# Seven dummy matmuls ahead of TensorE's first waits for the layer 0 weights

**Trace summary.** The page is one execution under the profiler, slowest core; times in us unless marked ns, Lnnn a source line. Parts: engine busy times, 40 slices in busy tenths (PEclk is TensorE's granted clock), DMA queues, the critical chain, the costliest instruction groups (busy, mean ns, idle before and its releaser), DMA issues.

```text
span 96.6 us, 1068 instructions; the slowest of 8 cores (95.1 to 96.6 us)
## 1 busy us (share of the span) xinstructions
PE 91.0 (94%) x330; PEld 62.3 (65%) x330; DVE 82.6 (85%) x71; ACT 59.2 (61%) x75; POOL 76.6 (79%) x42
## 2 busy tenths in 40 slices
PE   6997898999999999999999999999999999999960
PEld 6941455465467468587887558766855788788730
DVE  3489179869999999999999999999979999999311
ACT  2420086905996482849499598699678779655030
POOL 0013559951969999999999999999999999978910
PEclk9999999999999999999999999999999999999999
DMA  2989999999999968999987874993984000000000
GB/s 44 193 204 262 246 233 261 271 281 202 240 236 227 211 178 202 204 205 232 221 193 110 170 165 81 234 210 75 129 200 78 0 3 0 0 0 0 7 0 14
DMA packets 5442, 14.54 MB, mean 151 GB/s; under 512 B 997, under 2 KB 1341, under 8 KB 4813
## 3 DMA queue, kind: packets, MB, share of 16 engines
q1 hardware_dynamic: 5176, 14.41, 66.6%
q10 hardware_dynamic: 261, 0.07, 0.4%
HBM read 12.34 MB, written 0.05 MB: 128 GB/s over the span
## 4 chain that ended last, share of the span: by engine, by line
PE 86%; DMA 7%; SPq 2%; DVE 1%; POOL 1%; issue 1%; ACT 1%
PE acc_a L709 18%; PE banks L728 9%; PE banks L720 9%; PE banks L722 9%; PE acc_b L709 7%; DMA h_copies<-w_dram 7%; PE acc_a L720 6%; PE acc_a L722 6%; PE acc_a L728 6%; PE acc_b L728 3%; PE acc_b L722 3%; PE acc_b L720 3%; PE banks L709 2%; PE banks L672 2%; PE banks L743 1%; DVE y L518 1%
## 5 line engine op out<-in xcount | busy, mean ns | idle before, releaser
L410 POOL TENSOR_TENSOR prod_lo<-prod,prod_hi 128x1024 fp32r<-128x1024 f32 (+2 forms) x29 | 65.6, 2299 | 4.4 <-ACT prod_hi L484 4.2
L595 DVE TENSOR_TENSOR prod<-banks,x_copies 128x1024 f32<-128x1024 f32 (+1 forms) x24 | 36.0, 1527 | 1.9 <-issue 0.9
L484 ACT CAST prod_hi<-prod 128x1024 fp32r<-128x1024 f32 (+2 forms) x29 | 28.6, 1003 | 13.4 <-DVE prod L595 13.0
L709 PE MATMUL acc_a<-prod,w 128*128 128x512 f32 (+1 forms) x44 | 21.0, 598 | 1.3 <-POOL w L396 1.2
L720 PE MATMUL banks<-prod_hi,w_hi 128*128 128x512 f32 x38 | 15.8, 417 | 0.0
L722 PE MATMUL banks<-prod_hi,w_lo 128*128 128x512 f32 x38 | 15.0, 395 | 0.0
L709 PEld LDWEIGHTS acc_a<-prod,w 128*128 128x128 f32 (+1 forms) x44 | 8.0, 189 | 9.4 <-issue 5.7
L604 DVE TENSOR_TENSOR prod_lo<-banks,prod_hi 128x1024 fp32r<-128x1024 f32 (+2 forms) x11 | 12.9, 1169 | 0.0
L484 ACT CAST prod_hi<-banks 128x1024 fp32r<-128x1024 f32 (+2 forms) x11 | 10.7, 972 | 2.8 <-DVE banks L595 2.7
L728 PE MATMUL banks<-prod_lo,w_hi 128*128 128x512 f32 x38 | 11.9, 395 | 0.0
L720 PE MATMUL acc_a<-prod_hi,w_hi 128*128 128x512 f32 (+1 forms) x25 | 11.6, 462 | 0.3 <-issue 0.3
(11 more groups left out here) (58 smaller groups left out, 100.8 us busy)
## 6 DMA issues: line engine op xcount, KB each, us to landing
x_copies<-x_dram SPq DMA_DIRECT2D x3, 1024.0 KB, 13.5
h_copies<-h SPq DMA_DIRECT2D x8, 256.0 KB, 5.8
x_rot<-rot_dram SPq DMA_DIRECT2D x2, 960.0 KB, 14.8
x_rot<-rot_dram SPq DMA_DIRECT2D x2, 720.0 KB, 12.3
x_copies<-x_dram SPq DMA_DIRECT2D x2, 512.0 KB, 12.7
x_copies<-x_dram SPq DMA_DIRECT2D x4, 256.0 KB, 13.5
x_thrice<-thrice_dram SPq DMA_DIRECT2D x4, 240.0 KB, 12.0
w<-w_dram SPq DMA_DIRECT2D x2, 384.0 KB, 14.7
```

What stands on the lines that cost most here:

```text
L410: nc.gpsimd.tensor_tensor(prod_lo[:rows, lo, :nt, :], prod[:rows, 2 * p:2 * p + nt, :], prod_hi[:rows, hi, :nt, :].bitcast(f32), ALU.subtr ...
L484: nc.scalar.copy(prod_hi[:rows, hi, :nt, :], of[:rows, :nt, :]).then_inc(hi_ready, 1)
L595: nc.vector.tensor_tensor(to, first, second, ALU.mult).then_inc(prod_ready, len(group))
L709: last = nc.tensor.matmul(acc, w[:rows, t, :], prod[:rows, p + e, :], start=first and e == 0, stop=final and e == nt - 1)
```

**Timings so far.**

| what | before |
| --- | --- |
| time, median of 3 runs | 98.5 us (98.19 to 99.37) |
| the profiled execution's own time | 98.46 us |
| its span, slowest core (core 2) | 96.6 us |
| spans of the 8 cores | 95.1 to 96.6 us |
| TensorE matmuls busy | 91.0 us (94%) |
| VectorE, GpSimd, ScalarE busy | 82.6, 76.6, 59.2 us |
| granted TensorE clock, mean of a core | 0.994 to 1.0 |
| idle of TensorE before L709 into acc_a, ended by GpSimd's sum of the weights | 1.2 us in 2 waits, longest 0.9 us |

**Reference program.**

```
h0 = relu(einsum('bid,bjd,ijs->bsd', x, x, W0) + b0)            # x: (512, 40, 32), W0: (40, 40, 128)
next_hidden, direct0 = h0[:, :64, :], h0[:, 64:, :]
direct1 = relu(einsum('bid,bjd,ijs->bsd', x, next_hidden, W1) + b1)   # W1: (40, 64, 128)
y = sum(concatenate([direct0, direct1], axis=1), axis=-1)
```

**Change tried.** Seven matmuls are added that multiply the first chunk of `x_cut` by its own first 128 columns (float32r, 512 columns) into `acc_b`, which layer 0's second chunk later starts afresh. Two stand ahead of the first tile of pair 0, one ahead of its second tile, two ahead of pair 1 and two ahead of pair 3, each time in front of the waits. Waits for the weight pieces are placed behind the dummy matmuls of their pair; pair 0 keeps its own waits per tile.

```diff
+FILL_FIRST, FILL_SECOND, FILL_CUT = (2, 1), 2, 2
...
                 tiles = [(e, t + (T0 if pair.layer else 0)) for e, t in enumerate(pair.tiles)]
+                if g == 1:
+                    fill(FILL_SECOND)
                 for i, (a, e) in enumerate(W0_PIECES):
-                    if pair.layer == 0 and c == 0 and a <= pair.tiles[0 if g == 0 else -1] < e:
+                    if pair.layer == 0 and c == 0 and g and a <= pair.tiles[-1] < e:
                         pe.wait_ge(w0_summed, i + 1)
...
                     for e, t in tiles:
                         if g == 0:
+                            fill(FILL_FIRST[e])
                             pe.wait_ge(prod_ready if e else first_tile_ready, 1)
                             pe.wait_ge(w0_summed, e + 1)
...
                 else:
+                    if g == PAIRS0 - 1:
+                        fill(FILL_CUT)
                     if pair.layer == 0 and c < START:
                         pe.wait_ge(w0_lo_ready, 1)
...
+            def fill(count):
+
+                for _ in range(count):
+                    nc.tensor.matmul(acc_b[:], x_cut[:, 0, :S0], x_cut[:, 0, :], start=True, stop=True)
```

**After the run.** The kernel now needs 12.5% more time.

The changed kernel takes 110.86 us (110.54 to 111.33, six executions) against 98.53 us for the kernel before (median of six). The ratio is 1.125, with a 95% interval of 1.117 to 1.132: 12.3 us slower. One of the six executions of the kernel before took 109.09 us; its clocks are not on record.

The account below looks back on a forecast made before the run. Where the change acts, the kernel was taken to wait for layer 0's weights and their GpSimd sum. Seven dummies add 1.6 us, mostly hidden in waits, leaving +0.0 to +0.2 us on core 2: 98.6 us, between 97.8 and 99.3 us.

Parts of the forecast that it names:

- What the dummies could buy is the clock, and there is nothing to win back: Start of the kernel: granted clock already 1.00 in the emptiest stretch, TensorE busy a quarter of the time; gain nothing.
- the sum: Whole kernel, core 2: the added matmuls less the waits that hide them, +0.0 to +0.2 us.
- the chances: Whole kernel: 0.05 for faster by over 2%, 0.92 for within 2%, 0.03 for slower by over 2%.
- Seven dummies of 0.23 us each, 1.6 us in all: TensorE at pairs 0, 1 and 3: added float32r matmuls, each 0.23 us by a like one's pitch, 1.6 us together.
- The two ahead of pair 1 fit in its pause: TensorE before pair 1: two dummies take 0.46 us and fit in the 0.88 us of slack.
- pair 3 comes 0.2 us later: TensorE ahead of pair 3: two dummies take 0.46 us, the pause hides 0.27 us, leaving 0.2 us of delay.
- the slowest core moves by 0.0 to 0.2 us: Core 2, whole span: summed effect of all seven dummies, +0.0 to +0.2 us.
- Cores with early weights are pushed by more, inside their slack: Cores whose weights land earlier: more of the 1.6 us is pushed, but their spans are up to 1.5 us shorter.
- The delay reaches the end unchanged: After pair 3: TensorE has hardly a gap, so the 0.2 us reaches the end, unless modelled ends hide a longer pause.
- The strongest way to the other side: Other executions or cores: gaps cost clock or slow later matmuls; dummies save a microsecond or more, 96.4 us; faster-by-over-2% chance 0.05.

**Why the prediction was wrong.**

The prediction was 98.6 us, between 97.8 and 99.3, with a chance of 0.03 for slower by over 2%. Point by point:

- **What the dummies could buy is the clock, and there is nothing to win back: this is the step that failed.** The reading was right, a granted clock of 1.00 in a stretch with TensorE a quarter busy. The question was one-sided: it asked whether pauses cost clock and never whether filling them might. The lower level, 0.81, was in no row of the profile of before. The means of 0.994 to 1.0 were no hint of it either: on cores 0, 3 and 5 every stretch up to 93 us has 1.00, and only the last 3 us, in which TensorE has nothing left to do, have 0.71 to 0.77. One of the later executions of the kernel before took 109.09 us, which fits the low clock, though its clocks are not on record. The cost of a lower clock was put at nothing in the sum and nearly at nothing in the chances; measured, it is 11.9 us.
- **Seven dummies of 0.23 us each, 1.6 us in all:** right at clock 1.00. The last two took 0.46 us on a core at full clock (14.59 to 15.05 us) and 0.52 us on one at 0.81.
- **The two ahead of pair 1 fit in its pause, pair 3 comes 0.2 us later, the slowest core moves by 0.0 to 0.2 us:** nearly right. The latest start of pair 3 went from 15.50 us to 15.79 us. The three at pair 0 and two at pair 1 were hidden in the wait for the weights: the six cores at the low clock show no wait for the summed weights any more.
- **Cores with early weights are pushed by more, inside their slack:** right. The median core started pair 3 at 14.2 us before and at 15.3 us after, 1.1 us later (a little of it is the low clock from 11 us on).
- **The delay reaches the end unchanged:** right. Behind the start of pair 3 nearly every core at clock 1.00, with either kernel, took 81.0 to 81.1 us.
- **The strongest way to the other side was a faster kernel, 96.4 us, by clock won back:** no kernel with dummies is told from the one before as faster. The lowest medians beside it, 101.75 against 101.99 us with the three dummies at pair 0 alone (101.41 without one execution of 521 us) and 105.63 against 109.55 us with zeros in all seven, lie within the spread of the executions. The clock was the right thing to name, with the wrong sign.

On a chip where the clock didn't fall with the change, the changed kernel took 99.34 us against 98.92, ratio 1.001 (0.995 to 1.006): the sum of the prediction describes the program at full clock. Why the clock falls with the change on one chip and not on another is not explained. On a further chip, where the clock of the profiled kernels falls for some 8 us and comes back, the one before took 102.0 us and kernels with the dummies of pair 0, pair 1 or pair 3 alone 101.8 to 102.3 us.

Open stays which of the first five dummies bring the fall; those of pair 3 cannot, as they run at 15.3 us on the slowest core, over 3 us behind it. Groups of dummies alone were only run on chips where even the whole change brought no fall, or was not beside them. Current or power was not measured either: that it is what the operands draw is argued from the zeros and not shown. The Trainium skill, page TensorE: Matmul & The Clock Gate, Part 1, says of its peak-current limiter that all-zero operands don't trip it. The zeros agree for the dummies, and the rest of the kernel, with its real operands, still had 4 of 32 cores at the low clock.

**What to carry to other kernels.**

Before filling a pause of TensorE on all cores, ask both questions of the clock: what the pause costs, and what the filling may cost. If the rows show a granted clock of 1.00 through the pause, a dummy with real data can win no clock there and may, as here, lose a tenth of the kernel; if one is needed, feed it zeros, though even then two of four executions took 110 us. Read the clock of every core and of several executions on more than one chip, and split the span at a point behind the change: work behind it of 81.1 us or of 93.0 us told the whole difference in one subtraction.

**What the hardware showed that was not expected.**

- The low clock comes by pairs of cores (0 and 1, 2 and 3, 4 and 5, 6 and 7): in every execution with cores at about 0.83 in the mean it was 2, 4, 6 or 8 of them, in whole pairs.
- Chips differ in it: in the first measurement, whose chip is not on record, the changed kernel had four or six cores at about 0.83 in all six executions (at 0.81 from 12 us to the end in the profiled one), on one it had none in ten, and on one, where only parts of the change ran, the level came and went, with means of 0.92 to 0.97 on most cores. The Trainium skill, page TensorE: Matmul & The Clock Gate, Part 1, says that the limit is held while the load lasts. The first of these agrees; on the last the clock was back at 1.00 from 28 to 40 us with TensorE busy all 12 us.
- At 0.81 a float32 instruction of 512 columns slows by 2.10 / 1.73 = 1.21, near 1 / 0.81, and a float32r matmul only by 1.84 / 1.63 = 1.13, from 0.233 to 0.263 us. So the low clock cost 11.9 / 96.6 = 12.3% of the span, and not the 23% of 1 / 0.81.
- Seven matmuls of real data, five of them (1.2 us) in the first 10 us, in a kernel whose engine is busy for the next 80 us anyway, moved the share of cores at the low clock from a quarter to seven in eight on one chip.
- TensorE can be slow at a printed clock of 1.00. In the execution of 521 us, with the three dummies at pair 0 alone, every core reads 1.0, and a matmul of `prod_hi` and `w_lo` into `banks` has a mean of 1.69 us instead of 0.40 us. On a core of the changed kernel that started late, the first eight matmuls behind the warm-up took about 0.45 us each instead of 0.23. The cause of either stays open.
